# Second attention layer: four score banks in pairs for the row maximum, one VectorE instruction for each pair, two banks for the exponent

### What is the reference?

```python
# x: (16, 512, 256) float32, NH = 16 heads, HD = 16
q = x @ Wq + bq            # (b, 16 heads, 512, 16)
k = x @ Wk + bk            # (b, 512, 16), one for all heads
v = x @ Wv + bv
scores = einsum('bhqd,bkd->bhqk', q, k) / sqrt(HD)
probs = softmax(scores, axis=-1)      # subtracts the row maximum
out = einsum('bhqk,bkd->bhqd', probs, v)
x = layernorm(x + out @ Wo + bo)
```

### Which lines change?

For the second attention the exponent's ring goes from three banks to two and the maximum's ring from three to four. The four are used as two pairs: two blocks of maximum scores go to the two banks of a pair, and VectorE reduces 128x2x512 to 128x2 in one instruction. The turn of the maxima takes a pair too. The order of TensorE's work in a slot alternates maximum and exponent scores, two of each ahead of the sums and two behind. The first attention's values are unchanged.

```diff
--- before.py
+++ after.py
@@ -161,8 +161,11 @@
 
 
 
-    E_BANKS, M_BANKS = (2, 3) if causal else (3, 3)
-    row_parts = [(0, 0), (0, P), (1, 0), (2, 0)] if causal else [(qb, 0) for qb in range(TB)]
+    E_BANKS, M_BANKS = (2, 3) if causal else (2, 4)
+
+
+    M_WIDE = 1 if causal else 2
+    row_parts = [(0, 0), (0, P), (1, 0), (2, 0)] if causal else [(0, 0), (0, S), (1, 0), (1, S)]
     NM = row_parts[-1][0] + 1
     last_of_part = [qb == TB - 1 or row_parts[qb + 1][0] != row_parts[qb][0] for qb in range(TB)]
 
@@ -179,7 +182,7 @@
 
     TURNS = ([("max", 0), ("max", 1), ("exp", 0), ("max", 2), ("max", 3), ("exp", 1), ("exp", 2), "sums", ("exp", 3)]
              if causal else
-             [("exp", 0), ("max", 0), ("exp", 1), ("exp", 2), ("max", 1), "sums", ("max", 2), ("exp", 3), ("max", 3)])
+             [("max", 0), ("exp", 0), ("max", 1), ("exp", 1), "sums", ("max", 2), ("exp", 2), ("max", 3), ("exp", 3)])
 
     def e_bank(head, part):
         return (head * NE + part) % E_BANKS
@@ -193,16 +196,15 @@
     for b in range(-2, NB + 1):
         for s in range(H):
             bm, hm = (b, s + LEAD) if s + LEAD < H else (b + 1, s + LEAD - H)
-            parts_here = range(NM) if exists(bm) else ()
-            bank_uses += [("max", (bm * H + hm) * NM + part) for part in parts_here if part < 2]
+            uses = [("max", (bm * H + hm) * NM + part) for part in range(NM)] if exists(bm) else []
             bt, gt = next_group(b, s // GH)
             if not causal and s % GH == MAX_AT and exists(bt):
-                bank_uses.append(("turn", bt * GROUPS + gt))
-            bank_uses += [("max", (bm * H + hm) * NM + part) for part in parts_here if part >= 2]
+                uses.insert(min(1, len(uses)), ("turn", bt * GROUPS + gt))
+            bank_uses += uses
     place_of = {use: i for i, use in enumerate(bank_uses)}
 
     def m_bank(use):
-        return place_of[use] % M_BANKS
+        return place_of[use] % (M_BANKS // M_WIDE) * M_WIDE
 
     with ExitStack() as ctx:
         def sb(n, shape, dt=F32):
@@ -312,7 +314,7 @@
 
         def m_emptied(use):
 
-            i = place_of[use] - M_BANKS
+            i = place_of[use] - M_BANKS // M_WIDE
             if i < 0:
                 return m_reduced, 0
             kind, n = bank_uses[i]
@@ -363,10 +365,11 @@
                                     at(pe, *m_emptied(("max", n)))
                                 w = (qb + 1) * P if causal else S
                                 kr = ks[0:MAX_ROW, hm, 0:w] if causal else ks[0:MAX_ROW, par if bm is b else 1 - par, :]
-                                mm = pe.matmul(m_ps[:, m_bank(("max", n)), col:col + w], qs[0:MAX_ROW, hm, qb * P:(qb + 1) * P],
+                                bk = m_bank(("max", n)) + col // S
+                                mm = pe.matmul(m_ps[:, bk, col % S:col % S + w], qs[0:MAX_ROW, hm, qb * P:(qb + 1) * P],
                                                kr, start=True, stop=not causal)
                                 if causal:
-                                    mm = pe.matmul(m_ps[:, m_bank(("max", n)), col + qb * P:col + w], unit[:], mask[:],
+                                    mm = pe.matmul(m_ps[:, bk, col + qb * P:col + w], unit[:], mask[:],
                                                    start=False, stop=True)
                                 if last_of_part[qb]:
                                     mm.then_inc(m_scored, 1)
@@ -736,8 +739,11 @@
                                 n = (bm * H + hm) * NM + part
                                 col = mx[:, hm * TB + qb:hm * TB + qb + 1]
                                 if not causal:
-                                    dve.wait_ge(m_scored, n + 1)
-                                    dve.tensor_reduce(col, m_ps[:, m_bank(("max", n)), :], AX.X, ALU.max).then_inc(m_reduced, 1)
+                                    if qb % 2 == 0:
+                                        dve.wait_ge(m_scored, n + 1)
+                                        bk = m_bank(("max", n))
+                                        dve.tensor_reduce(mx[:, hm * TB + qb:hm * TB + qb + 2], m_ps[:, bk:bk + 2, :],
+                                                          AX.X, ALU.max).then_inc(m_reduced, 1)
                                 elif qb == 1:
 
                                     dve.wait_ge(m_scored, n + 1)
```

### Where does the old version spend its time?

One profiled execution on the slowest core, in us unless ns is written; L12 is line 12 of the kernel. 1 busy time (PEld: TensorE's weight loads), 2 busy tenths in 40 slices (PEclk: granted clock), 3 DMA queues, 4 the chain that ended last, 5 costly groups with the idle time before them and its releaser, 6 DMA issues. The chain is left out here.

```text
span 3394.2 us, 60198 instructions
## 1 busy us (share of the span) xinstructions
PE 2891.7 (85%) x19160; PEld 2156.5 (64%) x19160; DVE 2155.1 (63%) x5261; ACT 1816.8 (54%) x3453; POOL 1626.5 (48%) x1752
## 2 busy tenths in 40 slices
PE   4999999999996666399999939999999999996575
PEld 3677777767764555399999924555555555546565
DVE  4667676676764444544444428888888888864566
ACT  2555555555563333166666626666666666652244
POOL 5455464554633777678888841122122122014466
PEclk8999999999997788699999969999999999995588
DMA  4556656565543566678888852323323322204432
GB/s 97 121 97 129 115 100 134 96 129 111 104 83 119 188 206 204 207 136 143 145 145 145 141 127 72 87 64 82 88 64 82 88 63 63 51 23 162 135 107 84
DMA packets 271532, 385.04 MB, mean 113 GB/s; under 512 B 36478, under 2 KB 218239, under 8 KB 262016
## 3 DMA queue, kind: packets, MB, share of 16 engines
q1 hardware_dynamic: 213248, 292.27, 36.8%
q0 software_dynamic: 57984, 88.91, 13.0%
HBM read 197.54 MB, written 180.88 MB: 111 GB/s over the span
## 5 line engine op out<-in xcount | busy, mean ns | idle before, releaser
L535 ACT ACTIVATE l_probs<-l_ps_exp 128x512 f32<-128x512 f32 (+1 forms) x1792 | 944.0, 570 | 641.2 <-PE l_ps_exp L389 638.0
L366 PE MATMUL l_ps_max<-l_k_stack,l_q_stack 126*128 126x512 f32 (+3 forms) x2048 | 754.8, 388 | 45.3 <-DMA l_k_stack<-l_k_stacked 22.7
L740 DVE TENSOR_REDUCE l_row_max<-l_ps_max 128x1 f32<-128x512 f32 x1024 | 661.5, 682 | 131.9 <-PE l_ps_max L366 125.6
L389 PE MATMUL l_ps_exp<-l_q_stack,l_k_stack 128*128 128x512 f32 (+3 forms) x2048 | 696.5, 382 | 11.1 <-ACT l_probs L535 10.5
L366 PEld LDWEIGHTS l_ps_max<-l_k_stack,l_q_stack 126*128 126x128 f32 x2048 | 394.6, 193 | 187.8 <-DVE l_row_max L740 88.3
L413 PE MATMUL l_ps_o<-l_probs,l_v_ones 128*32 128x512 f32 (+3 forms) x4096 | 465.7, 527 | 24.0 <-POOL l_probs L790 11.7
L2154 POOL DMA_INDIRECT x_sum<-e_y_tile,e_x_tile x272 | 422.7, 1554 | 118.9 <-issue 76.6
L389 PEld LDWEIGHTS l_ps_exp<-l_q_stack,l_k_stack 128*128 128x128 f32 x2048 | 370.6, 191 | 131.8 <-ACT l_probs L535 62.7
L790 POOL TENSOR_SCALAR_AFFINE_SELECT l_probs<-l_probs 128x384 f32<-128x384 f32 (+1 forms) x512 | 198.0, 411 | 333.0 <-ACT l_probs L535 333.0
L1905 POOL DMA_INDIRECT e_sorted_rows<-e_x_rows,e_positions x256 | 279.1, 1090 | 99.8 <-issue 76.2
L754 DVE TENSOR_REDUCE l_row_max<-l_ps_max 128x1 f32<-128x384 f32 (+1 forms) x512 | 302.2, 613 | 2.5 <-PE l_ps_max L369 2.3
(11 more groups left out here) (322 smaller groups left out, 6669.1 us busy)
## 6 DMA issues: line engine op xcount, KB each, us to landing
l_q_stack<-l_q_stacked SPq DMA_DIRECT2D x384, 128.0 KB, 4.8
e_x_tile<-e_sorted_rows SPq DMA_DIRECT2D x272, 138.0 KB
l_q_stacked<-l_q_parts SPq DMA_DIRECT2D x32, 1024.0 KB, 4.5
l_k_stack<-l_k_stacked SPq DMA_DIRECT2D x192, 128.0 KB, 7.2
l_x_terms<-x_sum SPq DMA_DIRECT2D x48, 512.0 KB, 6.0
l_k_stacked<-l_k_parts SPq DMA_DIRECT2D x16, 1024.0 KB, 4.8
e_x_tile<-e_sorted_rows SPq DMA_DIRECT2D x72, 132.0 KB, 2.2
l_x_to_turn<-x SPq DMA_DIRECT2D x16, 512.0 KB, 4.6
```

The lines of the kernel that those rows point to most:

```text
L366: mm = pe.matmul(m_ps[:, m_bank(("max", n)), col:col + w], qs[0:MAX_ROW, hm, qb * P:(qb + 1) * P], kr, start=True, stop=not causal)
L389: mm = pe.matmul(e_ps[:, e_bank(s, bk), col:col + w], kr, qs[:, s, q0:S], start=True, stop=True)
L535: act.activation(probs[:, g % 2, j, c * S:c * S + width[c]], e_ps[:, e_bank(s, c), 0:width[c]], ACT.Exp, scale=SCALE).then_inc(e_exped, 1)
L740: dve.tensor_reduce(col, m_ps[:, m_bank(("max", n)), :], AX.X, ALU.max).then_inc(m_reduced, 1)
```

### How fast was the old version?

| | |
|---|---|
| time, median of 3 runs | 3397.43 us (3391.53 to 3397.48) |
| profiled execution: its own time | 3396.11 us |
| profiled execution: span of the core | 3394.2 us |
| granted TensorE clock, mean over the span | 0.921 |
| TensorE, VectorE, ScalarE, GpSimd busy | 85%, 63%, 54%, 48% |

### Faster or slower?

Run time went up by 1.6%.

| | before | after |
|---|---|---|
| median | 3395.1 us (4 runs) | 3449.89 us (3442.86 to 3451.53, 4 runs) |
| ratio, 95% interval | | 1.0158 [1.0142, 1.0174] |
| profiled execution: own time | 3396.11 us | 3451.51 us |
| its span | 3394.2 us | 3449.6 us |
| granted clock over the span | 0.921 | 0.923 |

The account below looks back on a forecast made before the run. It took TensorE to bound the second attention; 16 x (1.3 + 0.4 - 1.0) = +11 us, cut to +5 us for less VectorE lag, gave 3402 us, range 3378 to 3426.

Parts of the forecast that it names:

- The side: Whole kernel: slower by over 0.2%, given a chance of 0.41, against 0.33 for faster and 0.26 for within 0.2%.
- The sum: Second attention, 16 batches: 16 x (1.3 exponent banks + 0.4 shared bank - 1.0 maximum waits) = +11 us.
- less lag of VectorE: Last step of the forecast: VectorE lagging less gives some time back, so +11 us was taken as +5 us.
- That TensorE is the limit and VectorE's saved time is worth little: Second attention: TensorE busy 192.74 of 200 us; most of the 80 us saved on VectorE lies off the path.
- estimated at 1206: VectorE's maximum over 1,024 elements: 682 + 4 x 131 = 1206 ns, against 1,364 ns for two over 512.
- the relief of VectorE removes 1.0 us of TensorE's waits per batch: TensorE's short gaps behind a maximum, a few times per batch of 62 us: 1.0 us per batch counted as removable.
- this delay lets the wait for the shared bank grow by 0.4 us, once per batch: Wait at 2557.01 (1.41 us): the wide maximum starts after both blocks are scored, so the freeing subtraction ends later; +0.4 us.
- two exponent banks cost 1.3 us per batch: Exponent path: about 0.25 us lost in each of 9 heads per batch, instead of 0.15 in about 6; +1.3 us.
- the new spacing: Two exponent banks: the next user of a bank comes four matmuls later, 4 x 0.23 = 0.93 us.

### Why was the prediction wrong?

The prediction was 3402 us (3378 to 3426), a small loss of 5 us; measured were 3449.89 us, a loss of 55 us. The side was right, with a chance of 0.41 for it; the size was ten times off. The sum gave +11 us, and the step from there to +5 us, "less lag of VectorE", had no number behind it. In lengths of a batch (16 of them), one change after the other:

| kernel | mean of 15 intervals, us | step | full batch, us | step |
|---|---|---|---|---|
| before | 61.47 | | 63.54 | |
| new order | 62.30 | +0.83 | 64.34 | +0.80 |
| and two exponent banks | 63.34 | +1.04 | 65.37 | +1.03 |
| and a fourth, single maximum bank | 63.19 | -0.15 | 65.39 | +0.02 |
| and pairs with one maximum for two banks | 64.81 | +1.62 | 67.01 | +1.62 |

The 15 intervals include the shorter ones at both ends. By the full batches the loss is 16 x 3.47 = 55.5 us.

**The main cause.** TensorE sets the pace of the second attention (busy 192.74 of 200 us before the change), and all three parts of the change give it more to wait for. The largest is the pairwise maximum: taking it back alone, with all else as changed, brought 3449.89 us to 3424.42 us (ratios 1.0158 [1.0142, 1.0174] and 1.0096 [1.0078, 1.0114]), 1.62 us per batch, 26 of the 55 us. Then come the exponent bank with 16 us and the order with 13 us, each as measured behind the one before it in the table.

**That TensorE is the limit and VectorE's saved time is worth little: right.** VectorE's maximum over two banks took 1223 ns, estimated at 1206, and saved 141 ns per pair. The saved time came out as idle time of VectorE: its waits for TensorE ahead of the maximum grew from 125.6 to 214.2 us.

**That the relief of VectorE removes 1.0 us of TensorE's waits per batch: the step that failed.** It judged the maximum by VectorE's busy time and not by when banks come free. Between 2200 and 2800 us the weight loads waited 5.7 us for the maximum before the change, beyond the stretch of 0.84 us behind the output sums, which is 0.6 us per batch and not 1.0, and 5.3 us with the change in: the relief removed next to nothing. A fourth bank used singly, with two exponent banks, gave nothing (65.37 and 65.39 us for a full batch). The pairs cost 1.62 us. With the pair ring alone, and two narrow maxima in it, the kernel took 3433.9 us: the turn of the maxima takes one pair, so the next maximum scores need the very pair that VectorE is reading in the same slot. At one of the four turns of a batch TensorE's weight load waited 0.38 us in that kernel, and 0.58 us with the long instruction. The changed kernel loses 0.96 us per batch in slots with a turn and 0.66 us at transposes that need the shared bank, compared with single banks. At the larger of these, 0.49 us, a 1.22 us instruction that starts when both blocks are scored stands ahead of the subtraction that frees the bank. How the 1.62 us divide between the ring, the late start and the length is read from one trace of each kernel (0.81 us for the ring) and not settled by the times.

**That this delay lets the wait for the shared bank grow by 0.4 us, once per batch: near in size, but at another place, and only one place of several.** The row that it named, the turn of x with 1.41 us of idle time, has 1.63 us with the pairs and with single banks alike, so the pairs add nothing there; with the new order alone it has 1.90 us. What they lengthen is the idle time before the transpose of the raw output in the third slot: 2.19 us, against 1.69 us with single banks and 1.76 us before the change. Putting the subtraction ahead of the maximum cut it to 1.06 us, and the kernel still took 3454.94 us, as the waits behind three of the four turns of the maxima rose to 0.59 to 0.72 us. VectorE's place in a slot was tight against two banks at once; relieving one loaded the other.

**That two exponent banks cost 1.3 us per batch: right in mechanism, close in size.** The estimate was that a bank is free 1.15 us after its scores start while its next user comes four matmuls, 0.93 us, later. It put one exponent at 2.06/4 = 0.52 us; four of them overlap in that stretch and each takes 0.60 us, so the bank is held until 2508.11, and the weight load at 2508.16 follows 0.05 us later. The sum comes to nearly the same. In the trace of the changed kernel both exponent scores ahead of the sums wait (0.42 and 0.19 us of idle weight loads), and a third bank was worth 1.04 us per batch. How much depends on the order: with the old order two banks cost 168 us (1.0506), since there the third exponent score of a slot comes three matmuls after the first, whose bank it needs. The prediction counted with the new spacing and gave the reordering neither this gain nor a price of its own.

**The order itself was left out of the sum, without a reason.** The new order alone takes 3402.7 us against 3391.97 us of the kernel before on the same chip, 1.0043 [1.0026, 1.006]: the exponent's waits vanish, but the output sums wait longer for ScalarE's copy (6.7 us instead of 1.7 in 600 us) and the turn of x for the shared bank (9.3 instead of 4.7), and the weight loads for the maximum (11.7 instead of 5.7). That the copy comes later because the exponent scores now end the slot was read from the traces and not tried.

The count of banks leaves no way to keep all of it: 4 for the maximum, 3 for the exponent, 1 for the sums and 1 shared are 9. The Trainium skill, "PSUM — Partial Sum Buffer", Specifications (TRN2), gives 8 banks per partition; both kernels use exactly 8, and no run here tries more.

### What carries over to other kernels?

Where one engine fills a ring of banks and another empties it, judge a wider instruction by when each bank is released and what work it holds back, not by the busy time it saves: here 141 ns saved per pair on an engine that was not the limit cost the limiting engine 1.6 us per batch. Compare, for each bank, the time from the start of its matmul to its release with the time to its next user in issue order; two exponent banks in place of three cost 16 us with users four matmuls apart and 168 us with users three apart. When moving an instruction removes a wait and the time stays, look for the wait at the next bank before calling the first one harmless.

### What did the runs show of the hardware?

A maximum on VectorE from PSUM took 551 ns for 384 elements, 682 for 512 and 1223 for 1,024 across two banks in one instruction. Crossing the bank costs next to nothing by these numbers: (1223 - 682)/512 = 1.06 ns per element, against (682 - 551)/128 = 1.02 below it. The Trainium skill, "VectorE: DVE Perf Modes", in its section on the TRN2 errata, states (N + 151)/0.96 ns for an fp32 addition of two tensors. By that 1,024 elements take an estimated 1224 ns and 512 take 691; the traces agree within 1 ns and 9 ns for this other instruction, which reads PSUM.
